# Rebuilding the step of a fused cluster-smoothing and 1x1 convolution kernel

**Profiler page.** How to read it: one execution, slowest core, us unless ns; L and a number is a source line. 1 busy time by engine, 2 the same in 40 slices (tenths; PEclk the granted TensorE clock), 3 DMA queues, 4 the chain that set the end, 5 groups by cost and what they waited for, 6 DMA issues and landing times.

```text
span 3811.0 us, 95152 instructions
## 1 busy us (share of the span) xinstructions
PE 3768.6 (99%) x26742; PEld 3431.7 (90%) x26742; DVE 3636.3 (95%) x9299; ACT 3134.6 (82%) x8259; POOL 2235.2 (59%) x2539
## 2 busy tenths in 40 slices
PE   9899999999999999999999999999999999999988
PEld 9899999999999999999999999999999999999966
DVE  7899999999999999999999999999999999999987
ACT  5688888888888888888888888888888888888888
POOL 0465666656666565666656666566665656656554
PEclk9999999999999999999999999999999999999999
DMA  5566766667666666666667666676666666666654
GB/s 152 158 217 207 222 216 218 218 211 222 215 216 215 214 220 216 217 218 215 219 206 226 215 216 218 210 223 217 218 218 211 221 215 216 215 214 221 215 168 164
DMA packets 376728, 803.24 MB, mean 211 GB/s; under 512 B 49200, under 2 KB 49792, under 8 KB 376704
## 3 DMA queue, kind: packets, MB, share of 16 engines
q1 hardware_dynamic: 279168, 537.28, 46.1%
q0 software_dynamic: 97536, 265.68, 20.3%
HBM read 533.02 MB, written 269.75 MB: 211 GB/s over the span
## 4 chain that ended last, share of the span: by engine, by line
PE 91%; ACT 2%; DVE 2%; issue 1%; DMA 0%; DVEq 0%; POOL 0%; ACTq 0%; POOLq 0%
PE conv_ps L668 23%; PE sim_bank L633 22%; PE conv_ps L673 12%; PE yt_ps L621 11%; PE xt_ps L651 11%; PE sum_bank L564 6%; PE sum_bank L566 6%; ACT square L406 1%; DVE blend L531 1%; ACT y_hi L389 1%; DVE found L513 0%; DMA blend<-centre_table,rows 0%; ACT alpha L411 0%; DVE top L509 0%; ACT result L381 0%
## 5 line engine op out<-in xcount | busy, mean ns | idle before, releaser
L351 POOL DMA_INDIRECT blend<-centre_table,rows x1923 | 1882.2, 979 | 551.8 <-issue 529.0
L633 PE MATMUL sim_bank<-class_t,stage 128*128 128x80 f32 x7792 | 934.1, 273 | 0.9 <-DVE class_t L457 0.5
L633 PEld LDWEIGHTS sim_bank<-class_t,stage 128*128 128x128 f32 x7792 | 911.8, 192 | 1.9 <-issue 0.8
L531 DVE SCALAR_TENSOR_TENSOR blend<-blend,alpha,image 128x256 f32<-128x256 f32 x2048 | 856.8, 476 | 17.6 <-ACT alpha L411 17.6
L668 PE MATMUL conv_ps<-y_hi,w_hi 128*128 128x512 f32 x2048 | 858.4, 419 | 9.1 <-ACT y_hi L389 9.1
L406 ACT ACTIVATE square<-blend 128x256 bf16<-128x256 f32 x2048 | 831.1, 427 | 14.8 <-DVE blend L487 13.6
L381 ACT ACTIVATE result<-conv_ps,bias 128x512 f32<-128x512 f32 x1024 | 648.6, 685 | 231.6 <-PE conv_ps L673 231.5
L668 PE MATMUL conv_ps<-y_hi,w_lo 128*128 128x512 f32 x2048 | 810.1, 396 | 0.0
L423 ACT ACTIVATE image<-xt_ps 128x1024 f32 (+1 forms) x495 | 508.1, 1026 | 339.6 <-PE xt_ps L651 338.1
L497 DVE TENSOR_TENSOR y_lo<-yt_ps,y_hi 128x512 fp32r<-128x512 f32 x1024 | 658.8, 685 | 12.7 <-ACT y_hi L389 12.6
L472 DVE TENSOR_TENSOR x_lo<-xt_ps,x_hi 128x1024 fp32r<-128x1024 f32 x495 | 606.0, 1224 | 35.0 <-ACT x_hi L427 14.2
(11 more groups left out here) (81 smaller groups left out, 4031.7 us busy)
## 6 DMA issues: line engine op xcount, KB each, us to landing
out_dram<-result SPq DMA_DIRECT2D x512, 512.0 KB
stage<-in_x_dram SPq DMA_DIRECT2D x496, 512.0 KB, 4.7
blend<-centre_table,rows POOLq DMA_INDIRECT x1923, 3.6
blend<-in_x_dram SPq DMA_DIRECT2D x16, 512.0 KB, 3.7
blend<-centre_table,index POOLq DMA_INDIRECT x93, 2.8
centre_table<-centre POOLq DMA_DIRECT2D x16, 80.0 KB, 2.0
blend<-in_L_conv_fc_w_dram SPq DMA_DIRECT2D x1, 256.0 KB, 4.2
blend<-in_L_conv_centroids_dram SPq DMA_DIRECT2D x1, 80.0 KB, 2.0
```

The costliest lines, as they stand in the source:

```text
L351: pool.indirect_dma_start(blend[:, u, t, :], None, table, bass.IndirectOffsetOnAxis(place[:, t:t + 1], 0)).then_inc(s_gather[u], 16)
L531: last = nc.vector.scalar_tensor_tensor(blend[:, slot, t], blend[:, slot, t], alpha[:, u % 2, t:t + 1], place[:, t], ALU.mult, ALU.add)
L633: last = nc.tensor.matmul(sim_of(b, j, u)[:, t, :], stage_of(b, u)[:, k, t * P:(t + 1) * P], class_t[:, k, :], start=(k == 0), stop=(k == ...
```

**Timings so far.**

| What | Value |
|---|---|
| median of 3 runs | 3809.45 us (3808.92 to 3809.93) |
| the profiled execution's own time | 3812.82 us |
| its span in the profile | 3811.0 us |
| TensorE busy | 3768.6 us (99%) |
| TensorE weight loads busy | 3431.7 us (90%) |
| VectorE busy | 3636.3 us (95%) |
| ScalarE busy | 3134.6 us (82%) |
| GpSimd busy | 2235.2 us (59%) |
| mean granted clock, share of full speed | 0.998 |
| DMA | 211 GB/s over the span |

**Reference program.**

```python
sim = einsum('bchw,nc->bnhw', normalize(x), normalize(centroids))
idx = argmax(sim, axis=1)                      # class of each pixel
mask = one_hot(idx, 80)
cent = sum(mask * x) / max(count, 1)           # per image and class
delta = cent[idx] - x
alpha = exp(-mean(delta ** 2, over channels))
y = x + alpha * delta
out = relu(einsum('bchw,oc->bohw', y, fc_w) + fc_b)
```

**Modification.** One step is put in another order. TensorE now transposes x of block i first, and then does the sums of block i-1 and the similarities of block i+1 in turns, one matmul of each. VectorE takes the maximum and the search for block i+1 at the end of step i, and between them the differences of the block that is blended in the step after; the mask has two buffers. ScalarE weighs (squares, exponential) at the end of the step, for the step after. The two subtractions of y_lo become one of 1024 elements, after the blend. The stores of results are issued ahead of the load of the step two later. The last image and the first step of an image have variants of their own.

```diff
+    DELTA = BLOCKS + 1
-        mask = sb("mask", [P, T, N], FP32R)
+        mask = sb("mask", [P, 2, T, N], FP32R)
...
 # ScalarE, step
+                if taken(b, j, u):
+                    keep_index(b, j, u)
                 if live(b, j, u, 0):
                     act.wait_ge(s_xt, done(i))
...
                     nc.scalar.activation(x_hi[:, :, 0:C], xt_of(b, j, u), ACT.Copy).then_inc(s_hi, 1)
+                    if live(b, j, u, DELTA):
+                        weigh(b, j, u, DELTA)
...
 # VectorE, step (x_lo of the block before stays first)
-                if live(b, j, u, BLEND):
...
-                    for k in range(KC):
-                        dve.wait_ge(s_y_hi, done(n, KC) - KC + k + 1)
-                        nc.vector.tensor_tensor(y_lo[:, k], yt_ps[:, k], y_hi[:, k].bitcast(FP32),
-                                                ALU.subtract).then_inc(s_y_lo, 1)
                 if live(b, j, u, 0):
-                    dve.wait_ge(s_sim, done(i))
-                    nc.vector.reduce_max(top[:, :], sim_of(b, j, u), AX_X).then_inc(s_top, 1)
-                    dve.wait_ge(s_top, done(i))
-                    for t in range(T):
-                        last = nc.vector.max_index(found[:, t, :], ...)
-                    last.then_inc(s_found, 1)
                     dve.wait_ge(s_found, done(i))
-                    nc.vector.tensor_tensor(mask[:, :, :], ...
+                    nc.vector.tensor_tensor(mask[:, u % 2], ...
                 if live(b, j, u, BLEND):
...
                         last = nc.vector.scalar_tensor_tensor(blend[:, slot, t], ...
+                if live(b, j, u, CONV) and (live(b, j, u, 0) or entry(b, j, u)):
+                    rests(b, j, u)
+                if takes(b, j, u):
+                    maximum(i + 1, sim_ps, True)
+                if live(b, j, u, 0) and live(b, j, u, DELTA):
+                    differences(b, j, u, DELTA, delta_place(b, j, u))
+                if takes(b, j, u) and not late:
+                    search(i + 1, sim_ps)
...
 # TensorE, step (transposes into yt_ps stay first)
-                if live(b, j, u, 0):
+                if live(b, j, u, 0) and not taken(b, j, u):
...                  
-                if not alone(b, j, u) and not closes(b, j, u):
-                    sums(b, j, u)
                 if live(b, j, u, 0):
                     pe.wait_ge(s_lo, done(i - lag))
...
+                if takes(b, j, u):
+                    if turned:
+                        first = before_sums(b, j, u)
+                    pe.wait_ge(s_load[(u + 1) % U], landed(b * GROUPS + j + (u + 1) // U))
+                    pe.wait_ge(s_found, done(i))
+                    for t in range(T):
+                        for k, part in enumerate((x_hi, x_lo)):
+                            if turned:
+                                added = add_to_sums(u, first, t, part)
+                                if t == T - 1 and k == KC - 1:
+                                    added.then_inc(s_sum, 1)
+                            last = similarity(sim_ps, stage_of(b, (u + 1) % U), t, k)
+                    last.then_inc(s_sim, 1)
                 if live(b, j, u, CONV):
...
```

More of the change, by code:

```diff
@@ L163, in live, with schedule @@
             return b < B or lag >= BLOCKS
-        def schedule(eng, step, end_in_full=False):
+        def schedule(eng, step, end_in_full=False, apart=1, last_apart=False):
             def group(b, j):
@@ L170, in group, with image_steps @@
                     step(b, j, u)
-            def image_steps(b):
-                group(b, 0)
-                with eng.Fori(1, GROUPS) as j:
+            def image_steps(b, end=GROUPS):
+                for j in range(apart):
+                    group(b, j)
+                with eng.Fori(apart, end) as j:
                     group(b, j)
@@ L178, in schedule @@
             image_steps(1)
-            with eng.Fori(2, B) as b:
+            with eng.Fori(2, B - 1 if last_apart else B) as b:
                 image_steps(b)
+            if last_apart:
+                image_steps(B - 1, GROUPS - 1)
+                group(B - 1, GROUPS - 1)
             if end_in_full:
@@ L197, in closes, with taken, takes @@
             return isinstance(j, int) and j == 0 and u == 0 and live(b, j, u, 1)
+        def taken(b, j, u):
+            return live(b, j, u, 0) and live(b, j, u, CONV + 1)
+        def takes(b, j, u):
+            last = isinstance(b, int) and b == B - 1 and isinstance(j, int) and j == GROUPS - 1 and u == U - 1
+            return live(b, j, u, 0) and live(b, j, u, CONV) and not last
         def first_image(b):
@@ L238, in sim_of, with entry, pairs @@
             return sim_ps
+        def entry(b, j, u):
+            return tail(b, j, u) and isinstance(j, int) and j == 0 and u == 0
+        def pairs(b, j, u):
+            return tail(b, j, u) and live(b, j, u, BLEND) and not entry(b, j, u)
         def alpha_done(b, j, u, half):
             n = nth(b, j, u) - BLEND
-            return 2 * n - (TOTAL - BLEND) + half + 1 if tail(b, j, u) else done(n)
+            return 2 * n - (TOTAL - DELTA) + half + 1 if pairs(b, j, u) else done(n)
         def before(b, j, u):
@@ L258, in blend_place, with delta_place @@
             return ring_group(b, j) * U + u + 2 if u < 2 else ring_group(b, j, 1) * U + u - 2
+        def delta_place(b, j, u):
+            return ring_group(b, j, 1) * U + u - 1 if u else ring_group(b, j) * U + U - 1
         def rows_place(b, j, u):
@@ L266, in _, with store @@
             sp.dma_start(cent_in, centroids).then_inc(s_cent, 16)
+            def store(b2, j2, u2):
+                sp.wait_ge(s_result, done(nth(b2, j2, u2), OC))
+                sp.dma_start(out_v[b2, :, :, bass.ds((j2 * U + u2) * PIX, PIX)], result[:, u2 % 2]
+                             ).then_inc(s_store[u2 % 2], 16)
             def step(b, j, u):
                 i = nth(b, j, u)
+                if live(b, j, u, 0) and live(b, j, u, STORE + 2):
+                    if isinstance(j, int) and j * U + u < U + 2:
+                        store(b - 2, GROUPS - 2 + (j * U + u + 2) // U, (u + 2) % U)
+                    else:
+                        store(b - 1, j - 2 + (u + 2) // U, (u + 2) % U)
                 if live(b, j, u, 0):
@@ L282, in step @@
                                  allow_slow_non_contiguous=True).then_inc(s_in, 16)
[L283 to L290, removed]
+                if tail(b, j, u) and isinstance(j, int) and j == 0:
+                    if u == 0:
+                        store(b - 2, GROUPS - 1 - 1, U - 2)
+                        store(b - 2, GROUPS - 1 - 1, U - 1)
+                    store(b - 2, GROUPS - 1, u)
+                elif tail(b, j, u):
+                    store(b - 1, j - 1, u)
+            schedule(sp, step, apart=2)
             for slot in range(2):
@@ L370, in _, with weigh, keep_index @@
             nc.scalar.activation(w_hi[:, :, :], w_ps, ACT.Copy).then_inc(s_setup_act, 1)
+            def weigh(b, j, u, lag):
+                n = nth(b, j, u) - lag
+                slot = (u - lag) % U
+                act.wait_ge(s_delta, done(n))
+                halves = 2 if lag == BLEND else 1
+                for half in range(halves):
+                    part = slice(half * T // halves, (half + 1) * T // halves)
+                    for t in range(part.start, part.stop):
+                        nc.scalar.activation(square[:, t], blend[:, slot, t], ACT.Square,
+                                             accum_out=distance[:, slot % 2, t:t + 1]).then_inc(s_dist, 1)
+                    act.wait_ge(s_dist, done(n, T) - T + part.stop)
+                    if half == 0 and behind(b, j, u, lag + 2):
+                        act.wait_ge(s_y, done(n - 2))
+                    nc.scalar.activation(alpha[:, slot % 2, part], distance[:, slot % 2, part], ACT.Exp,
+                                         scale=-1.0 / C).then_inc(s_alpha, 1)
+            def keep_index(b, j, u):
+                i = nth(b, j, u)
+                act.wait_ge(s_found, done(i))
+                if behind(b, j, u, RING):
+                    act.wait_ge(s_rows, done(i - RING, 2))
+                nc.scalar.activation(index[:, bass.ds(ring_group(b, j) * U + u, 1)].rearrange("p a t -> p (a t)"),
+                                     found[:, :, 0], ACT.Copy).then_inc(s_index, 1)
             def step(b, j, u):
@@ L382, in step @@
                                              bias=bias[:, o:o + 1]).then_inc(s_result, 1)
+                if closes(b, j, u):
+                    act.wait_ge(s_cchain, b * 2)
+                    if behind(b, j, u, BLOCKS + 1):
+                        act.wait_ge(s_table, landed(b - 2))
+                    nc.scalar.activation(centre[:, :], sum_ps[:, 0:C], ACT.Copy, scale=count[:, 1:2]).then_inc(s_centre, 1)
                 if live(b, j, u, CONV):
@@ L389, in step @@
                         nc.scalar.activation(y_hi[:, k], yt_ps[:, k], ACT.Copy).then_inc(s_y_hi, 1)
```

(174 more changed lines are left out.)

**Effect.** Run time went up by 3.8%.

The changed kernel takes 3957.26 us (3950.75 to 3960.82, four runs) against 3809.69 us: a ratio of 1.0385, with a 95% interval of 1.0367 to 1.0403. It is slower by some 148 us, where 40 us were forecast.

What follows compares the result with a forecast made beforehand. The prediction took a new loop from transposes through similarities, maximum, differences and search to x_lo as the bound: 7.35 us a block, 0.08 more than now, 40 us over some 480 blocks, so 3850 us, range 3690 to 3960 us.

Steps and rivals of the forecast that it cites:

- The change takes work off both engines: VectorE and TensorE, nearly full mid-run: VectorE about 0.2 us a block less, TensorE's similarities and sums 2.35 us instead of 2.68.
- It closes a loop of 7.35 us a block, 0.08 more than now: Transposes 0.9, sums and similarities 2.35, delay to a reader 0.35, maximum and search 1.4, differences 1.15, x_lo 1.2 us.
- Similarities are held by weight loads; in turns 2.35 us: On TensorE, 80-column similarities cost 0.11 us each through weight loads; alternated with 256-column sums, both take 2.35 us, not 2.68.
- Over some 480 blocks this is 40 us: Whole run: the loop's extra 0.08 us a block, over some 480 blocks, adds 40 us; slower was given 0.55.
- The strongest way to the other side, about 3660 us by VectorE's work alone: Loads wholly hidden and loop delays shorter than read: VectorE alone sets about 6.95 us a block, 3660 us; faster given 0.37.
- If the alternation saves nothing, the time is near 4000 us: On TensorE, turns of sums and similarities save nothing: the loop is 7.7 us a block and the time near 4000 us.

**Why the prediction was wrong.**

**The outcome and its main cause.** The change makes the kernel slower by 148 us (ratio 1.0385) because two transfers now land after the engines that read them are ready. The load of x for the similarities, which are now a step ahead, comes late in about one step of four: with the load issued ahead of the older store, and nothing else of note changed, the kernel took 3903 us instead of 3957. The gather of the new centres, whose difference is now a step ahead, comes late at 14 image starts: with only the first block's gather taken off that chain (it then reads the centres of the image before) the kernel took 3890 us. With both edits it took 3834 us, so the two account for 123 of the 148 us. The forecast was 40 us, from steps that each take 0.08 us longer. That the time became longer, and lies within the stated range of 3690 to 3960 us by 3 us, is luck: the steps that were to lose 40 us gained some 14.

**"The change takes work off both engines": right.** VectorE is busy 117 us less, and TensorE's weight loads 100 us less. It was worth little, as the prediction said, because busy time no longer sets the step.

**"It closes a loop of 7.35 us a block, 0.08 more than now": right in mechanism, 0.12 us too long.** The loop runs from the transposes of x over sums and similarities, maximum, differences and search to x_lo and back. Measured, it is 7.23 us, and TensorE waits 0.24 us in it. The turns were sized at 2.35 us and took 2.46; the delay to the maximum was sized at 0.35 and took 0.27; maximum and search were sized at 1.4 and took 1.29. In the kernel with both stalls taken away, doing sums and similarities one after the other again raised the ordinary step from 7.23 to 7.50 us, so the loop does set it. But 7.23 us is 0.03 us less than the 7.26 us of the kernel before: the ordinary steps gained some 14 us and lost none of the 40 that were forecast for them.

**"Similarities are held by weight loads; in turns 2.35 us": near.** They cost 0.11 us an instruction before, with 80 columns to move. The Trainium skill, "TensorE: Matmul & The Clock Gate", section "LDWEIGHTS (loading the stationary operand)", ties a weight load's time to its columns, 128 of them giving an estimate of 107 ns; the trace's 0.11 us agrees. In turns the pair of products took 2.46 us, and one after the other 2.72.

**"Over some 480 blocks this is 40 us": the step that failed.** It took every step for an ordinary one. The prediction looked at engines only, put the waits for the load and for the gather at nothing, and never asked how much time the two had left once their readers moved a step ahead. The runs showed in its place:

- The load. In the kernel before it went out only 4.9 us after the transposes had freed its buffer, as the store ahead of it in SyncE's queue waits for ScalarE's result; it was used 5.8 us after its issue and took 4.7 us to land (medians). In the changed kernel it goes out 0.9 us after the transposes and is used about 6.2 us after its issue, but it takes 5.6 us to land (up to 6.9). So little is left that a delay of 0.4 us in ScalarE's queue at the start of a group, which delays the store and the load behind it, makes TensorE wait; that wait adds up to 69 us. With the load ahead of the store in the same queue it went out 0.2 us after the transposes and landed in 4.6 us, and the wait fell to 15 us. The Trainium skill, "Perfetto Trace Analysis", section "DMA Optimizations", says that, above all where there are loops, it may make sense to give loads and stores different issuing engines. No run here tries two engines; the runs agree in so far as the load goes out 0.7 us sooner with the store behind it.
- The gather. At an image's start the chain from the table's write over four gathers to the last landing took 10.2 to 11.2 us in the kernel before (median 10.6), and the difference came 11.2 us after the write. In the changed kernel VectorE is ready after 10.1 us, but the chain takes some 13 us, 2 of them more for the write alone (4.0 us instead of 2.0; it is issued 0.6 us behind a load now, 2.7 us before). With the landings of the kernel before VectorE would have waited about 0.8 us, by an estimate from these times and the 0.3 us from landing to start; it waits 2.7 to 4.4 us. Behind that wait, in which TensorE had no matmuls for 3.0 to 4.7 us, its granted clock is at the lower level of 1.2 GHz, which at one start that was read step by step costs 1.7 us more. Together they make the step 12.7 us instead of 7.3, fourteen times.

So the profile before shows that the room shrinks, but only a small part of the loss: with its landing times, by the estimates above, the load would have been in time (4.7 us of 6.2) and the gather late by less than 1 us. The larger part is that both transfers take longer to land in the changed order.

**The strongest way to the other side, about 3660 us by VectorE's work alone: did not come near.** It needed the loop's delays to be shorter; even with both stalls taken away the kernel is 0.5% slower than before.

**"If the alternation saves nothing, the time is near 4000 us": not what happened.** The measured 3957 us lies near this figure by another cause. The turns did save, 0.26 us a step.

**What stays open.** Some 20 us over the kernel before remain without the two stalls. The trace shows about 25 us of them as 0.24 us in the first step of each group, where ScalarE begins 0.4 us late at its loop's jump and y_lo, now ahead of the maximum, passes it on. Some 14 us more lie in the steps around an image's start, and the faster ordinary steps give some back. No run took the jump away. Nor does a run show why the load and the table's write land later. The place behind the store does not explain it for the load: in the kernel before one load in four also stood 0.64 us behind a store, and these landed in 4.7 us.

**What to carry to other kernels.**

When work is moved a step ahead, list every transfer that feeds it and compare its time from issue to landing with the room left after the move. Leave a margin, as the landing itself can take longer in the new order: here 5.6 us instead of 4.7, and 4.0 instead of 2.0. Include what stands ahead of the transfer in the queue, and the first round of each outer loop. A reordering that frees the busiest engines is only worth what the new loop of dependencies allows: add that loop up from the rows before counting freed time. Put loads ahead of stores in one queue where a load's wait is over sooner than a store's.

**What the runs showed of the hardware.**

- 16 weight loads of 128 columns and 8 of 80, each with its matmul, took 2.72 us as two runs and 2.46 us in turns of one sum and one similarity.
- The load of 512 KB landed in 4.7 us (median) in the kernel before and in 5.6 us in the changed kernel, in both issued close behind a store of 512 KB (median 0.71 us and 0.64 us); issued ahead of the store it landed in 4.6 us. So its place behind a store did not by itself set the time to land.
- The write of 80 KB landed in 2.0 us when issued 2.7 us behind a load of 512 KB, and in 4.0 us when issued 0.6 us behind one. No run changes this distance alone.
- At 14 image starts TensorE had no matmuls for 3.0 to 4.7 us, and behind each of these pauses the granted clock was at its lower level. In the kernel without these pauses the mean clock is 0.998.
